# Splitting the store and load of an attention stack into keys and queries, in a post-norm decoder layer

## The edit

The function that loads a stack is cut in two, one for keys and one for queries; each waits only for the store of its own parts. Where a step makes q of the stack that it loads, the order is now: load the keys, store the half of q that this stack needs, load the queries, issue the step's fetches, store what else was made in this step. Everywhere else the loads stay ahead of the step's stores, with the keys' three transfers now in front of the queries' three. No arithmetic changes.

```diff
-            def load_stack(n):
+            def stored(x, n):
                 kind, b, g = groups[n]
-                for x in "qk":
-                    w = qk_at[(x, kind, b, g // 2)]
-
-                    sp.wait_ge(parts_stored[w % 2], 16 * (w // 2 + 1))
+                w = qk_at[(x, kind, b, g // 2)]
+
+                sp.wait_ge(parts_stored[w % 2], 16 * (w // 2 + 1))
+
+            def load_keys(n):
+                kind, b, g = groups[n]
+                slot, h = n % RING, GH * (g % 2)
+                stored("k", n)
                 if n >= RING:
 
                     sp.wait_ge(exp_scores, TG * (n - RING + 1))
-                slot, h = n % RING, GH * (g % 2)
-                q_rows = parts_d[("q", kind)][b, g // 2, :, :, h:h + GH, :].rearrange("a d h n -> (a d) h n")
-                for lo, hi in ((0, 3), (3, 5), (5, 6)):
-                    sp.dma_start(QS[lo * DH:hi * DH, slot, :, :], q_rows[0:(hi - lo) * DH, :, :])\
-                        .then_inc(stack_loaded[slot], 16)
                 for part, (lo, hi) in enumerate(((0, 3), (3, 5), (5, 6))):
                     k_rows = parts_d[("k", kind)][b, g // 2, part, :, h:h + GH, :]
                     sp.dma_start(KS[lo * DH:hi * DH, slot, :, :],
                                  k_rows.unsqueeze(0).broadcast_to((hi - lo, DH, GH, S)))\
                         .then_inc(stack_loaded[slot], 16)
+
+            def load_queries(n):
+                kind, b, g = groups[n]
+                slot, h = n % RING, GH * (g % 2)
+                stored("q", n)
+                q_rows = parts_d[("q", kind)][b, g // 2, :, :, h:h + GH, :].rearrange("a d h n -> (a d) h n")
+                for lo, hi in ((0, 3), (3, 5), (5, 6)):
+                    sp.dma_start(QS[lo * DH:hi * DH, slot, :, :], q_rows[0:(hi - lo) * DH, :, :])\
+                        .then_inc(stack_loaded[slot], 16)
+
+            def load_stack(n):
+                load_keys(n)
+                load_queries(n)
...
-                urgent = any(("low", x, groups[n][0], groups[n][1], groups[n][2] // 2) in jobs
-                             for n in s.stacks for x in "qk")
-                if urgent:
-                    store_parts(jobs)
-                for n in s.stacks:
-                    load_stack(n)
+                now = [("low", "q", *groups[n][0:2], groups[n][2] // 2) for n in s.stacks]
+                now = [job for job in now if job in jobs]
+                if now:
+
+                    for n in s.stacks:
+                        load_keys(n)
+                    store_parts(now)
+                    for n in s.stacks:
+                        load_queries(n)
+                else:
+                    for n in s.stacks:
+                        load_stack(n)
                 for what, b in s.fetch:
                     fetch(what, b)
-                if not urgent:
-                    store_parts(jobs)
+                store_parts([job for job in jobs if job not in now])
```

## The computation

```python
# self-attention (x is [4, 512, 256]); res and scope are [4, 512, 512] functions of the gate
g = sigmoid(x @ Wg + bg)
log_pen = log(maximum(res(g) * scope(g), 1e-32))
q, k, v = split_heads(x @ Wq + bq), split_heads(x @ Wk + bk), split_heads(x @ Wv + bv)
probs = softmax(q @ k.T / sqrt(16) + log_pen)
x = layernorm(x + merge_heads(probs @ v))
# cross-attention over ctx_1024 [4, 512, 256]
q, k, v = split_heads(x @ Wq + bq), split_heads(ctx @ Wk + bk), split_heads(ctx @ Wv + bv)
x = layernorm(x + merge_heads(softmax(q @ k.T / sqrt(16) + mask * -1e9) @ v) @ Wo + bo)
# feed-forward, activations and weights rounded to 8-bit steps
h = fake_quant(silu(fq(x) @ fq(w_gate).T) * (fq(x) @ fq(w_up).T))
x = layernorm(x + h @ fq(w_down).T)
```

## The kernel as it stood

| | |
|---|---|
| time, median of 3 runs | 842.1 us (839.75 to 845.77) |
| time of the profiled execution | 842.73 us |
| its span | 840.9 us |
| PE (TensorE) busy | 670.0 us, 80% |
| DVE (VectorE) busy | 617.0 us, 73% |
| ACT (ScalarE) busy | 482.6 us, 57% |
| POOL (GpSimd) busy | 329.7 us, 39% |
| 16 DMA engines, mean rate | 64 GB/s, 53.85 MB moved |
| PE's waits for KS<-parts_kc | 22.8 us, twice in the span |

### Profiler output for the unedited kernel

The page is one execution under the profiler, slowest core; times in us unless marked ns, Lnnn a source line. Parts: engine busy times, 40 slices in busy tenths (PEclk is TensorE's granted clock), DMA queues, the critical chain, the costliest instruction groups (busy, mean ns, idle before and its releaser), DMA issues.

```text
span 840.9 us, 10699 instructions
## 1 busy us (share of the span) xinstructions
PE 670.0 (80%) x3348; PEld 266.7 (32%) x3350; DVE 617.0 (73%) x1576; ACT 482.6 (57%) x800; POOL 329.7 (39%) x417
## 2 busy tenths in 40 slices
PE   6078879998489799998997998987784999846663
PEld 3043224433122243452233433422221243223231
DVE  2988976696399876678977665687883678538996
ACT  3215566656247968545587794545564676835543
POOL 6106757567165414655642155464213001001314
PEclk9588999999699999999999999998998899997965
DMA  3531260401412322222122223322105210000002
GB/s 99 155 120 42 93 153 24 107 19 34 107 41 67 89 65 80 79 63 65 41 78 80 60 78 79 96 84 68 48 4 124 62 45 6 3 1 0 2 0 100
DMA packets 34887, 53.85 MB, mean 64 GB/s; under 512 B 4368, under 2 KB 25872, under 8 KB 34832
## 3 DMA queue, kind: packets, MB, share of 16 engines
q1 hardware_dynamic: 32912, 51.61, 21.7%
q10 hardware_dynamic: 1920, 1.57, 1.2%
HBM read 36.91 MB, written 14.68 MB: 61 GB/s over the span
## 4 chain that ended last, share of the span: by engine, by line
PE 40%; DVE 23%; POOL 11%; ACT 9%; DMA 8%; issue 7%; SPq 2%; ACTq 0%; POOLq 0%; DVEq 0%
PE ps L1465 9%; PE ps L1441 7%; POOL probs L668 7%; PE ps L1421 7%; DVE dist L949 6%; PE ps L1408 5%; PE ps L1324 4%; ACT probs L853 4%; DMA KS<-parts_kc 2%; PE ps L1401 2%; DMA xT<-in_xT 2%; DMA QS<-mT 2%; POOL parts L699 1%; PE ps L1445 1%; PE ps L1446 1%
## 5 line engine op out<-in xcount | busy, mean ns | idle before, releaser
L1421 PE MATMUL ps<-KS,QS 96*128 96x512 bf16 x512 | 200.8, 395 | 70.9 <-DVE mx L949 34.7
L853 ACT ACTIVATE probs<-ps 128x512 f32<-128x512 f32 x256 | 149.2, 597 | 142.2 <-PE ps L1446 109.1
L668 POOL TENSOR_TENSOR probs<-probs,penT 128x512 f32<-128x512 f32 x128 | 169.7, 1345 | 127.2 <-ACT probs L853 127.2
L1441 PE MATMUL ps<-QS,KS 108*128 108x512 bf16 x512 | 199.2, 389 | 19.4 <-ACT probs L853 13.4
L949 DVE CUSTOM_DVE_ANT_0 dist<-ps,lp 128x512 bf16<-128x512 f32 x256 | 169.6, 685 | 58.3 <-PE ps L1421 54.3
L853 ACT ACTIVATE probs<-ps,mask_col 128x512 f32<-128x512 f32 x256 | 167.2, 689 | 61.6 <-PE ps L1441 58.2
L949 DVE CUSTOM_DVE_ANT_0 dist<-ps,mask_rest 128x512 bf16<-128x512 f32 x192 | 126.9, 684 | 46.8 <-PE ps L1421 46.5
L1421 PEld LDWEIGHTS ps<-KS,QS 96*128 96x128 bf16 x512 | 50.6, 99 | 219.8 <-DVE mx L949 124.8
L1441 PEld LDWEIGHTS ps<-QS,KS 108*128 108x128 bf16 x512 | 50.5, 99 | 99.0 <-ACT probs L853 64.0
L1465 PE MATMUL ps<-probs,v_s 128*32 128x512 f32 x512 | 68.6, 607 | 15.5 <-POOL probs L668 15.5
L1465 PE MATMUL ps<-probs,v_c 128*32 128x512 f32 x512 | 69.7, 617 | 0.9 <-ACT probs L853 0.9
(11 more groups left out here) (186 smaller groups left out, 948.7 us busy)
## 6 DMA issues: line engine op xcount, KB each, us to landing
parts_qs<-parts SPq DMA_DIRECT2D x8, 384.0 KB, 2.7
parts_ks<-parts SPq DMA_DIRECT2D x8, 384.0 KB, 2.9
QS<-parts_qs SPq DMA_DIRECT2D x16, 192.0 KB
KS<-parts_ks SPq DMA_DIRECT2D x16, 192.0 KB
parts_kc<-parts SPq DMA_DIRECT2D x8, 384.0 KB, 2.6
parts_qc<-parts SPq DMA_DIRECT2D x8, 384.0 KB, 2.7
QS<-parts_qc SPq DMA_DIRECT2D x16, 192.0 KB
KS<-parts_kc SPq DMA_DIRECT2D x16, 192.0 KB
```

The lines of the kernel that those rows point to most:

```text
L668: g.tensor_tensor(probs[:, T % NP, :], probs[:, T % NP, :], penT[:, MUL_KT.index(kt), :], ALU.mult)\
L853: s_.activation(probs[:, T % NP, :], ps[:, EXP_BANKS[T % len(EXP_BANKS)], :], ACT.Exp, bias=bias)\
L1421: mm(ps[:, MAX_BANKS[(TG * n + i) % AHEAD], :], QS[0:SK, slot, j, t * P:(t + 1) * P], KS[0:SK, slot, j, :], start=True, stop=True).then_in ...
L1441: ins = mm(o, KS[0:SM, slot, j, kt * P:(kt + 1) * P], QS[0:SM, slot, j, :], start=True, stop=not logged)
```

## Expected

It took TensorE's two waits for a stack's last transfer, 22.8 us, as on the path; savings of 10.2 (first place), 8.8 (second) and 2 us (slow matmuls) sum to 21 us, giving 822 us, range 817 to 830.

## On the chip

Run time went down by 2.4%.

| | before | after |
|---|---|---|
| time, median | 843.36 us (839.75 to 845.77, 4 runs) | 822.99 us (821.76 to 823.27, 4 runs) |
| profiled execution, its time and span | 842.73, 840.9 us | 821.76, 820.0 us |
| TensorE's waits for a cross-attention stack | 22.8 us, twice | 1.2 us, once |

The ratio is 0.9759, with a 95% interval of 0.972 to 0.9798: 2.4% faster.

The account below looks back on a forecast made before the run.

Parts of the forecast that it names:

- That the stalls are on the path: TensorE's waits of 10.2 and 12.6 us for a stack's last transfer, 22.8 us, count fully because all engines drain there.
- The strongest rival: Both stalls are slack for VectorE's and GpSimd's work, waits reappear downstream, about 840 us; chance of within 1%: 0.06.
- First place: TensorE's wait at 211.6 us: the first stack is complete near 210, so all 10.2 us go.
- Second place: TensorE's wait at 640.2 us: stack complete near 644, about 4 us of wait stay and 8.8 go.
- the landing of the queries' 384 KB: After three load issues of about 1.5 us, the queries' data should land in about 4.5 us, an estimate.
- The milder rival: Landing takes 9 us whatever the size, which leaves about 832 us; no separate chance given.
- The long landing before comes from the next stack, which shares the bandwidth: Before the change, the next stack's six transfers follow at once and share bandwidth; the crowded load takes 9.3 us.
- 2 us from the clock: After each stall first matmuls take 0.61 us against a mean of 395 ns; about 1 us each goes.
- The other 30 stacks count nothing: Outside the two places, stacks only swap the order of keys and queries, counted as nothing.

## Afterwards

### Why the prediction was right, and where its steps were off

Forecast was 822 us; measured 822.99. The main cause of the gain is the one forecast: at two places in the span TensorE, ready for the next block's first tile, stood 10.2 and 12.6 us waiting for the last transfer of a stack (the queries and keys of one group of four heads, six transfers), the other engines soon idle behind it (in the 13 us of the second place VectorE was busy 0.9 us, ScalarE 1.1 and GpSimd 2.9); after the change these waits are 0 and 1.2 us, and the starts of the tile groups move by 10.0 and 11.4 us exactly there. These two places give 21.4 us together; the profiled span fell by 20.9 us.

- **That the stalls are on the path** was right. The strongest rival, that VectorE's and GpSimd's backlog takes the gain back downstream, would have left 840 us; 1.2 us were given back, by a small transfer that now runs beside the next stack and the weights (lands in 4.9 instead of 2.5 us, TensorE waits 2.15 us for it).
- **First place: all 10.2 us go, the stack complete ahead of need.** Right, and by more than forecast: the stack's data were through by 210 us (a DMA share of 0.00 from 210 to 212) and the tile started at 215.36. No wait for a stack is left.
- **Second place: complete 4 us after TensorE is ready.** Too cautious; 1.2 us. The term that was mis-sized is the landing of the queries' 384 KB, put at 4.5 us after the last issue; it took 2.6 us (628.15 to 630.74), which is 1.9 of the 2.6 us by which the gain there came out larger (11.4 instead of 8.8). The 4.5 us were taken between a store's 2.7 and the 9.3 us of the load before, and that long landing belonged to the shape of the keys' transfers first, and to the traffic only in part. The milder rival, 9 us for a landing whatever the size and 832 us in all, fell with this landing.
- **The long landing before comes from the next stack, which shares the bandwidth**: this reason for the slow load was the weaker one. With the next stack held back until the first had landed, the keys still took 6.7 us from the last issue instead of 9.3, and the time fell by half a per cent (839.96 against 844.5 us). What the forecast missed is that the keys' broadcast transfers run on three and two DMA engines of 16: with nothing else under way the engines at work behind the last issue were 3, then 2, then 1, until 6.5 us after it. With them cut into copies of 16 rows, in the old order of stores and loads, the kernel took 829.12 us against 842.56, the waits fell to 4.6 and 7.1 us, and the keys landed 2.8 us after their last issue.
- **Which half of the change pays**: the keys ahead alone (both halves of q still stored first) left waits of 1.75 and 4.35 us and took 832.92 us; the early store of the needed half alone left 2.8 and 9.7 us and took 831.88 (826 to 837). Each alone gives a ratio of 0.985, both together 0.976. Of 22.8 us of waits one takes 16.7 and the other 10.4, both together 21.6. They overlap, as both start the slow keys sooner; the last microseconds need both, the keys out of the way and the queries not behind the other half's store.
- **2 us from the clock** (matmuls at 0.61 us instead of 0.39 behind each stall, which would go with it): not at the first place. TensorE still idles 2.55 us there for the gate's diagonals, and the granted clock in the 2 us stretches from 214 to 218 is 0.61 and 0.54, matmuls at 0.63 us, as it was behind the long stall. At the second place the first matmul takes 0.39 us instead of 0.61, and the clock falls later, after the 2.15 us wait (0.63 and 0.52 from 644 to 648), for about 3.5 us instead of 5.7. About 1 us came back there, by our estimate: a new wait of 2.15 us costs only 1.2 us between this group and the next. So about half of this term was paid. It and the 2.6 us too little at the second place partly cancel in the sum, together with the wait that the forecast did not have; that the total came out within 1 us is in part luck.
- **The other 30 stacks count nothing.** Not contradicted: with the keys first in every stack and no other change the kernel took 846.88 against 844.5 us, ratio 1.0022 (0.9996 to 1.0049). A small cost is not excluded. The waits for the small transfer of the maxima's parts sum to 2.9 us before, 5.2 with the order swapped alone and 7.0 after the change.

The Trainium skill, DMA: Bandwidth & Descriptors, section Rules for kernel authors, says that a transfer's number of engines comes from its slowest dimension that is not 1, so that a leading broadcast of c copies, with c under 16, confines it to at most c engines. This case's traces agree: 3, then 2, then 1 engine at work behind the keys' loads (0.21, 0.13 and 0.06 of 16 engines), and all of them when the copies were issued apart (shares of 0.94 to 1.11 from 210 to 217 us).

### What to carry to other kernels

When a tile waits for several transfers, list for each when its data were ready and when it was issued: what is ready long before goes ahead of whatever the queue has to wait for, and of a store only the part that the load needs stands in front of it. Before reordering, look at the DMA share behind the slow transfer; where it is a few engines' worth, as here 3, 2 and 1 of 16, try the transfer's shape first. That fix acts wherever the transfer stands, and pays where something waits for it: it took 13.4 us off here with the order left alone, though at the start of the launch a wait for VectorE took its gain back. Two remedies for one stall overlap, so neither's gain measured alone may be added to the other's; the new order and the cut-up transfers together were not run.

### What the runs showed of the hardware that was not expected

- A keys' load and a queries' load of the same 384 KB, each in three transfers of 48, 32 and 16 rows, land very differently: data still moved until about 194 us, 6.5 us after the last issue, for the keys with a broadcast outer dimension, and 2.6 us after it for the queries. One DMA engine moved 18 to 26 GB/s.
- Queries issued behind such narrow transfers, with the next stack behind them, are as late as the keys were: TensorE waited 10.68 and 12.72 us for them instead of 10.21 and 12.63 for the keys. No run separates what the narrow transfers ahead and the next stack behind have in that.
- A small transfer from ScalarE's queue, the maxima's parts, took 4.9 us to land beside the next stack's and the weights' loads, and 2.5 us with little else under way.
- Behind a wait of 2.55 us and the two matmuls for the gate's diagonals the granted clock was 0.61 and 0.54 in two stretches of 2 us (the first place after, matmuls at 0.63 us), while the 1.2 us wait at the second place was followed by matmuls at full clock (0.39 us).
- Executions differ by microseconds at places that the program does not change: two kernels with the same program up to the eighth of the 32 tile groups started that group 3.55 us apart.
